# Two sums into y put behind the pull of du, and the side stages placed anew

## The chip, the cores and the metric

One core of one Trainium2 chip. Its engines run at the same time and each takes its own instructions in order: TensorE (PE) multiplies matrices, VectorE (DVE), ScalarE (ACT) and GpSimd (POOL) work elementwise, SyncE (SP) issues DMAs. They meet through semaphores. The metric is the device time of one launch in microseconds.

## The reference

128 images of 64 tokens and one class token (65 positions, 64 channels) go through a token mean, a LayerNorm and two branches that are added back. The first is a selective scan (Mamba) with 128 inner channels and 48 states, followed by a Fourier mix; the second a mixture of 8 experts with the best 2 chosen:

```python
h = mean(einsum('bijf,hf->bijh', x, W) + b, -1); h = concat(cls, h)
# scan, for 128 channels d and 48 states n
dA = delta * A;  dB_u = delta * u * Bm
cum = exp(reversed cumsum of dA)
xs = cumsum(dB_u * cum) / (cum + 1e-12)
y = einsum('bldn,bln->bld', xs, Cm) + u * D;  y = y * silu(res)
x = x + y @ w_out
f = relu(ln(x) @ fc1);  F = rfft(f);  mix with Wr, Wi, relu;  irfft;  @ fc2
# experts
p = top2(softmax(tokens @ router));  out = tokens + sum_e p_e * (gelu(tokens @ w1[e]) @ w2[e])
```

All of it is fp32 up to small exact pieces.

## The kernel before, in words

The images go in 8 blocks of 16. An iteration i does the selective scan of block i in 48 steps (n = 0 to 47), each for one group of states, on tiles of 128 x 1024: 16 images of 64 positions. Iteration 0 stands alone, iterations 1 to 6 are a hardware loop of three turns with two iterations in each (`iterations`, L281 and L336: at the end of a turn every engine branches back by itself, so a branch is taken behind iteration 2 and behind iteration 4), and iteration 7 follows. One step is, by engine:

- PE, in steps with n % 3 = 0: the **pull**, which spreads the rows of du over the partitions into PSUM (psDU), for this step and the next two. It waits until DVE is through with the product of the step before.
- DVE: the **product** psX = psDU * Bt (L1010), then the **scan** (L1019) with the decay a.
- ACT: **exp** (L767), which makes the a of the step, then **tanh** (L776), which makes its m; before exp it also copies the ends of an earlier scan.
- POOL: **wz** = xs * Ct (L509), behind the scan, then **m** = m * wz (L516), behind tanh.
- PE adds both into psY over the states: **w(n)**, the sum of wz, and **z(n)**, the sum of m. In step n it issues z(n-3) and then w(n-2).

There are two wz buffers and three m buffers, which gives the waits that matter: wz(n) waits for w(n-2); the scan of n waits until POOL has made wz(n-2); tanh(n) waits for z(n-3). In six steps (7, 15, 23, 31, 39, 47, the **double steps**, `BOTH`) POOL has nothing to do: DVE keeps the scan in PSUM, waits for tanh(n), and does two more products (L1029, L1032); PE then adds one sum only, which is called w, and tanh(n+3) waits for that.

Between these stand some 130 **side stages**: the work of block i+1 ahead of its scan (LayerNorms, conv, softplus, written in `PRE`) and that of block i-1 behind it (`EARLY`, `LATE`: the ends of the scan, projection, spectral part, routing, experts, output). Each has a **place**, a number from 0 to 143 in the table at L60 to L77. `side_work_at` issues a stage on its engine in step place // 3, at the first, second or third spot of the step. For PE the spots are: 0 behind the pull and ahead of z, 1 between z and w, 2 behind w. For DVE: 0 between product and scan, 1 and 2 behind the scan, 2 behind the double step's products. For ACT: 0 ahead of exp, 1 between exp and tanh, 2 behind tanh. For POOL: 0 and 1 between wz and m, 2 behind m. The order on an engine is thus fixed, and a stage whose input isn't there holds up all that is queued behind it on that engine.

Stages spoken of below: `turn` (PE, 32 matmuls that transpose and average the input of the next block), `tail_*` and `yg*` (the last position of the scan, spread over PE, DVE, ACT, POOL), `v*` (softplus: `v1` on PE, `v1_abs` and `v_exp` on ACT, `v0_rnd` and `v1_rnd` on DVE, `v0_err` to `v1_du` on POOL), `f0_b`, `dft0`, `mix0` (spectral part on PE, with `_out` on ACT), `hid*`, `route*`, `pick*`, `gate*`, `acc*` (experts), `fin1` (ACT), `out_turn` (PE) and `out_out` (ACT) at the end of a block.

Of the kernel before, what the change touches and what calls it, by code (L numbers as in the profile page):

```python
# [42 lines left out]
NBLK = NIMG // BI  # L43
# [4 lines left out]
NG, GR = 3, 16  # L48
# [8 lines left out]

EARLY = """yg:1 tail_U:6 tail_A:1 tail_dBu:3 tail_a:7 tail_ax:2 tail_x:2 tail_z:2 tail_y:9 yg_last:11 proj:13 x1:15  # L60
    hx:11 hx_b:17""".split()
PRE = """pads:16 turn:16 h_out:19 ln0_c:19 ln0_s:20 ln0_v:24 ln0_r:23 ln0_d:23 ln0_x:23 ln2_c:26 ln2_s:27 ln2_v:31
    ln2_r:27 ln2_d:27 ln2_a:27 res0:31 res0_t:30 res0_g:30 res1:31 res1_t:33 res1_g:32 cv0_a:35 cv0_b:37
    cv0_t:39 cv0_u:37 cv1_a:40 cv1_b:40 cv1_t:43 cv1_u:41 v0:44 v0_abs:44 v1:48 v1_abs:46 v_exp:46 v0_rnd:45
    v0_err:44 v0_log:44 v0_sum:44 v0_du:44 bc0:50 bc0_out:46 v1_rnd:45 v1_err:45 v1_log:45 v1_sum:47
    v1_du:47 bc1:51 bc1_out:50 bc_keep:51 d_keep:51 dsum:49 du_move:51 s_keep:53 d_last:54""".split()
LATE = """ln3_c:60 ln3_s:61 ln3_v:61 ln3_r:62 ln3_d:62 f0_a:65 f0_b:67 f0_out:67 dft0:69 dft0_out:68 mix0:70
    mix0_out:73 fc20:73 fc20_out:75 f1_a:74 f1_b:75 f1_out:76 dft1:79 dft1_out:77 mix1:79 mix1_out:78
    fc21:79 fc21_out:79 idft:82 hA:83 ln4_c:86 ln4_s:86 ln4_v:88 ln4_r:87 ln4_d:87 logits:90 logits_out:89
    hid0:91 hid0_out:91 route0:95 hid1:91 hid1_out:93 route1:95 hid2:96 hid2_out:95 route2:95 hid3:97  # L70
    hid3_out:97 route3:95 gelu0:97 pair_exp:98 route4:96 route5:96 comb0:99 comb0_out:100 comb1:101
    comb1_out:104 pick0:101 gate0:104 pick1:102 gate1:104 pick2:104 gate2:104 pick3:104 gate3:107 acc0_a:109
    acc0_b:109 fin0:112 hid4:112 hid4_out:114 hid5:118 hid5_out:122 hid6:123 hid6_out:122 hid7:124
    hid7_out:128 gelu1:133 pick4:130 gate4:134 pick5:136 gate5:135 pick6:137 gate6:136 pick7:137 gate7:137
    acc1_a:139 acc1_b:142 fin1:143 out_turn:142 out_out:143""".split()
TURNS = [(name, int(turn)) for name, turn in (entry.split(":") for entry in EARLY + PRE + LATE)]
EARLY, PRE, LATE = ([entry.split(":")[0] for entry in stages] for stages in (EARLY, PRE, LATE))  # L77
STAGES = EARLY + PRE + LATE
LOG_EXP = "natural_log_exp_and_others"
# [21 lines left out]
def build(nc, x, packed, out):  # L101
    with ExitStack() as ctx:
        def sb(name, shape, dt=F32):
            return ctx.enter_context(nc.sbuf_tensor(name, shape, dt))
# [38 lines left out]
        gate2 = sb("gate2", [128, 2, T])  # L143
# [21 lines left out]
        yg = sb("yg", [128, T])  # L165
        x1 = sb("x1", [128, TH])
        hx = sb("hx", [128, TH])
# [12 lines left out]
        def share(who, cols, rows=128):  # L180
            o = used[who]
            used[who] += cols
            assert used[who] <= ROOM, (who, used[who])
            return room[0:rows, o:o + cols]
# [17 lines left out]
        dsum = share("pre", T)  # L202
# [4 lines left out]
        hA = share("post", TH)  # L207
# [56 lines left out]
        def on_pool(n):  # L264
            return n % DST not in BOTH

        def pool_count(i, n):

            return i * ONCE + seen(n) if n >= 0 else i * ONCE + seen(n + DST) - ONCE
# [5 lines left out]
        def both_count(i, n):  # L275
            return i * len(BOTH) + seen_both(n) if n >= 0 else i * len(BOTH) + seen_both(n + DST) - len(BOTH)

        def at_least(eng, name, value):

            if not isinstance(value, int) or value > 0:  # L280
                eng.wait_ge(s[name], value)  # L281
# [34 lines left out]
        def side_work_at(place, work, i, ip, pre, post):  # L316

            for name, turn in TURNS:
                if name in work and turn == place:
                    if name in PRE and pre:
                        work[name](i + 1, 1 - ip)
                    if name not in PRE and post:
                        work[name](i - 1, 1 - ip)

        def side_work_alone(names, work, b, p):
            for name in names:
                if name in work:  # L330
                    work[name](b, p)

        def iterations(eng, iteration):

            iteration(0, 0, True, False)
            with eng.Fori(0, NBLK // 2 - 1) as j:  # L336
                iteration(j * 2 + 1, 1, True, True)
                iteration(j * 2 + 2, 0, True, True)
            iteration(NBLK - 1, 1, False, True)
# [86 lines left out]
        def _(pool):  # L426
# [92 lines left out]

            side_work_alone(PRE, work, 0, 0)  # L520
            iterations(pool, iteration)
            side_work_alone(EARLY + LATE, work, NBLK - 1, 1)

        @block.scalar
        def _(act):
# [257 lines left out]
            for n in (DST - 2, DST - 1):  # L783
                keep_end(n, 1)
            side_work_alone(EARLY + LATE, work, NBLK - 1, 1)

        @block.vector
        def _(dve):
# [248 lines left out]
            iterations(dve, iteration)  # L1037
            side_work_alone(EARLY + LATE, work, NBLK - 1, 1)

        @block.tensor  # L1040
        def _(pe):
            def mm(o, lhsT, rhs, start=True, stop=True):
                return pe.matmul(o, lhsT, rhs, start=start, stop=stop, skip_group_check=True)  # L1043
# [296 lines left out]
            def out_turn(b, p):  # L1340
                pe.wait_ge(s["fin_ready"], b * 2 + 2)
                for e in range(HI):
# [5 lines left out]
                         out_turn=out_turn)  # L1348

            def add_up(n, rhs):  # L1350
                g = n % DST // NG
                for t in range(4):
                    last = mm(psY4[rows(t), g // 4, :], folded(g), rhs[:, t * QM:(t + 1) * QM], start=False, stop=False)
                return last

            def add_w(i, n):
                if on_pool(n):
                    pe.wait_ge(s["w_done"], pool_count(i, n))
                else:
                    pe.wait_ge(s["once_done"], both_count(i, n))  # L1360
                add_up(n, wz[:, n % 2, :] if on_pool(n) else m[:, n % 3, :]).then_inc(s["w_added"], 1)

            def add_z(i, n):
                if on_pool(n):
                    pe.wait_ge(s["z_done"], pool_count(i, n))
                    add_up(n, m[:, n % 3, :]).then_inc(s["z_added"], 1)

            def iteration(i, ip, pre, post):
                pe.wait_ge(s["du_moved"], (i + 1) * 48)
                for n in range(DST):  # L1370
                    N = i * DST + n
                    if n % NG == 0:
                        g = n // NG
                        at_least(pe, "dBu_done", N)
                        for c in range(2):
                            last = pulled(psDU[:, c, :], g, (g // 4 + c) % 4, head(du[:, ip, :])[:, c * HI:(c + 1) * HI, :])
                        last.then_inc(s["du_set"], 1)
                    side_work_at(3 * n, work, i, ip, pre, post)
                    if n >= 3 or post:
                        add_z(i, n - 3)  # L1380
                    side_work_at(3 * n + 1, work, i, ip, pre, post)
                    if n == 2:
                        if post:
                            pe.wait_ge(s["yg_ready"], i)
                        for q in range(4):
                            for t in range(4):
                                mm(psY4[rows(t), q, :], diag(q), head(u[:, :])[:, t * IQ:(t + 1) * IQ, :],
                                   start=q % 2 == 0, stop=False)
                    if n >= 2 or post:
                        add_w(i, n - 2)  # L1390
                    side_work_at(3 * n + 2, work, i, ip, pre, post)

            side_work_alone(PRE, work, 0, 0)
            iterations(pe, iteration)
            for n in range(3):
                add_z(NBLK, n - 3)
                if n < 2:
                    add_w(NBLK, n - 2)
# [73 lines left out]
```

## Time and profile before

| | us |
|---|---|
| median of three runs | 2207.04 |
| lowest and highest | 2204.92, 2223.89 |
| profiled execution, its own time | 2203.98 |
| its span | 2202.2 |
| mean granted TensorE clock | 0.707 of full speed |

In the span PE is busy for 1491.8 us, DVE for 1690.1, ACT for 1390.6 and POOL for 1682.2. Read it as a pipeline that repeats: the product of step 0 starts at 320.1, 573.6, 828.7, 1078.8, 1337.0, 1587.4 and 1836.0 us in iterations 1 to 7, so an iteration takes 249 to 258 us, and the first one 232.

### The profile page before, as it was taken

How to read it: one execution, taken by the hardware profiler on the slowest of the kernel's cores; microseconds unless marked ns; L12 is line 12 of the kernel's file. 1: busy time of each engine (PE TensorE's matmuls, PEld its weight loads, DVE VectorE, ACT ScalarE, POOL GpSimd, SP SyncE). 2: the span in 40 equal slices, each digit the busy share in tenths (PEclk: the TensorE clock that was granted, in tenths of full speed). 3: DMA queues.
4: the chain of work that ended last, by engine and by line, in shares of the span. 5: the costliest groups of instructions: out<-in, count | busy, mean ns of one | idle time of the engine just before them, and what ended most of it. 6: DMA issues, size and time to landing. Idle time of an engine off the chain costs nothing.

```text
span 2202.2 us, 32531 instructions
## 1 busy us (share of the span) xinstructions
PE 1491.8 (68%) x11694; PEld 677.7 (31%) x11694; DVE 1690.1 (77%) x1335; ACT 1390.6 (63%) x1809; POOL 1682.2 (76%) x793
## 2 busy tenths in 40 slices
PE   4375667676866667586776677676776766686674
PEld 3131124242433224242242324232242423142352
DVE  1378987898879887798978887888978888988501
ACT  2376556785577665686677764776667865586422
POOL 0479987987989787896979788797889788996600
PEclk7576557796788667696677767786678857595655
DMA  1623542344423432244423443244424433333000
GB/s 68 166 65 111 130 107 59 99 103 107 98 64 105 115 92 80 81 113 100 102 59 105 107 98 85 66 118 97 113 59 114 108 88 84 78 79 70 14 1 5
DMA packets 66845, 193.31 MB, mean 88 GB/s; under 512 B 14448, under 2 KB 22640, under 8 KB 66416
## 3 DMA queue, kind: packets, MB, share of 16 engines
q1 hardware_dynamic: 61040, 175.11, 32.7%
q10 hardware_dynamic: 5632, 15.98, 2.0%
q8 instruction: 98, 1.61, 0.3%
q14 instruction: 75, 0.61, 0.1%
HBM read 172.96 MB, written 13.84 MB: 85 GB/s over the span
## 4 chain that ended last, share of the span: by engine, by line
PE 25%; DVE 23%; POOL 17%; issue 14%; ACT 12%; ACTq 1%; POOLq 0%; DVEq 0%
PE ps L1043 25%; POOL wz L509 9%; DVE xs L1019 8%; DVE ps L1010 6%; POOL m L516 4%; ACT a L767 3%; DVE ps L1019 2%; ACT m L776 2%; DVE ps L1029 1%; DVE room L898 1%; ACT L561 1%; POOL room L462 1%; ACT ln L563 1%; DVE m L1032 1%; POOL room L446 1%
## 5 line engine op out<-in xcount | busy, mean ns | idle before, releaser
L509 POOL TENSOR_TENSOR wz<-xs,Ct 128x1024 f32<-128x1024 f32 x336 | 735.8, 2190 | 273.6 <-DVE xs L1019 203.8
L1019 DVE TENSOR_TENSOR_SCAN xs<-a,ps 128x1024 f32<-128x1024 f32 x336 | 768.2, 2286 | 113.2 <-ACT a L767 72.4
L516 POOL TENSOR_TENSOR m<-m,wz 128x1024 f32<-128x1024 f32 x336 | 793.2, 2361 | 36.2 <-ACT m L776 4.6
L776 ACT ACTIVATE m<-dsum_t,eps_col,Ahalf 128x1024 f32<-128x1024 f32 x384 | 474.2, 1235 | 299.1 <-PE ps L1043 291.5
L1010 DVE TENSOR_TENSOR ps<-ps,Bt 128x1024 f32<-128x1024 f32 x384 | 472.5, 1231 | 93.5 <-PE ps L1043 76.1
L767 ACT ACTIVATE a<-delta_t,Aneg 128x1008 f32<-128x1008 f32 x384 | 431.2, 1123 | 67.8 <-issue 63.4
L1043 PE MATMUL ps<-m,pack 128*32 128x256 f32 x3072 | 321.6, 510 | 116.8 <-POOL m L516 94.0
L1043 PE MATMUL ps<-wz,pack 128*32 128x256 f32 x2688 | 281.8, 501 | 116.6 <-POOL wz L509 115.5
L1043 PE MATMUL ps<-room,pack 128*32 128x260 f32 (+5 forms) x1056 | 258.7, 592 | 97.4 <-DVE room L841 31.6
L1043 PE MATMUL ps<-du,pack 32*128 32x512 f32 x512 | 200.3, 868 | 158.1 <-DVE ps L1010 133.9
L1043 PEld LDWEIGHTS ps<-m,pack 128*32 128x32 f32 x3072 | 87.1, 130 | 338.0 <-POOL m L516 223.0
L1043 PEld LDWEIGHTS ps<-room,pack 128*32 128x32 f32 (+4 forms) x1056 | 118.2, 215 | 231.5 <-issue 66.8
L1043 PEld LDWEIGHTS ps<-wz,pack 128*32 128x32 f32 x2688 | 70.8, 127 | 286.2 <-POOL wz L509 217.8
L1043 PEld LDWEIGHTS ps<-du,pack 32*128 32x128 f32 x512 | 49.9, 238 | 231.6 <-DVE ps L1010 174.9
L1019 DVE TENSOR_TENSOR_SCAN ps<-a,ps 128x1024 f32<-128x1024 f32 x48 | 110.1, 2294 | 8.7 <-ACT a L767 5.6
L1043 PE MATMUL ps<-room,pick 24*128 24x260 bf16 x128 | 39.0, 406 | 80.5 <-DVE room L898 54.7
L751 ACT ACTIVATE x_end<-xs 128x16 f32<-128x16 f32 x336 | 73.3, 218 | 26.2 <-DVE xs L1019 25.8
L898 DVE TENSOR_TENSOR room<-ps,room 128x520 f32<-128x520 f32 x64 | 44.0, 688 | 42.6 <-PE ps L1043 25.0
L1043 PE MATMUL ps<-pack,room 64*65 64x8 f32 (+2 forms) x640 | 69.8, 262 | 7.9 <-DVE room L861 4.0
L1043 PEld LDWEIGHTS ps<-pack,room 64*65 64x65 f32 (+2 forms) x640 | 65.5, 185 | 25.4 <-ACT room L625 11.0
L1029 DVE SCALAR_TENSOR_TENSOR ps<-m,ps 128x1024 f32<-128x1024 f32 x48 | 59.0, 1229 | 12.6 <-ACT m L776 10.8
L1043 PE MATMUL ps<-tokd,room 128*128 128x128 f32 x256 | 61.9, 406 | 4.7 <-DVE H L818 4.7
(171 smaller groups left out, 1572.3 us busy)
## 6 DMA issues: line engine op xcount, KB each, us to landing
delta_t<-delta_scratch SPq DMA_DIRECT2D x128, 520.0 KB, 4.7
dsum_t<-dsum_scratch SPq DMA_DIRECT2D x128, 520.0 KB, 6.4
Bt<-bc_scratch SPq DMA_DIRECT2D x24, 520.0 KB, 8.0
Ct<-bc_scratch SPq DMA_DIRECT2D x24, 520.0 KB, 7.9
room<-x_dram SPq DMA_DIRECT2D x16, 512.0 KB, 6.2
delta_scratch<-room ACTq DMA_DIRECT2D x8, 520.0 KB, 2.7
dsum_scratch<-room ACTq DMA_DIRECT2D x8, 520.0 KB, 2.9
bc_scratch<-room ACTq DMA_DIRECT2D x8, 390.0 KB, 3.0
```

The source lines that it names most:

```text
L446: pool.tensor_tensor(s_abs[h], s_exp[h], s_abs[h], ALU.subtract).then_inc(s["soft_step"], 1)
L462: pool.tensor_tensor(du_f[:, cols(h)], delta[:, cols(h)], u[:, cols(h)], ALU.mult)\
L509: pool.tensor_tensor(img(wz[:, p, :], GRID), img(xs[:, p, :], GRID), head(Ct[:, ip, n % NG, :]), ALU.mult).then_inc(s["w_done"], 1)
L516: pool.tensor_tensor(m[:, n % 3, :], m[:, n % 3, :], wz[:, p, :], ALU.mult)\
L751: act.activation(x_end[:, p, n, :], xs[:, n % 2, GRID - 1::GRID], ACT.Copy, scale=2.0)\
L767: act.activation(a[:, n % 2, :, 1:GRID], img(delta_t[:, g % 2, :])[:, :, 1:GRID], ACT.Exp, scale=Aneg[:, n:n + 1]).then_inc(s["a_ready"], 1)
L776: act.activation(img(m[:, n % 3, :], GRID), head(dsum_t[:, g % 2, :]), ACT.Tanh, scale=Ahalf[:, n:n + 1], bias=eps_col[:, 3:4]).then_inc(s ...
L898: dve.tensor_tensor(two(hid[:, r % 4, :]), side[:, :, 0:Q], two(hid[:, r % 4, :]), ALU.mult)\
L1010: dve.tensor_tensor(img(flat(psX), GRID), img(flat(psDU), GRID), head(Bt[:, ip, n % NG, :]), ALU.mult)\
L1019: dve.tensor_tensor_scan(to, a[:, p, :, :].rearrange("p e l -> p (e l)"), flat(psX), 0.0, ALU.mult, ALU.add).then_inc(s["x_done"], 1)
L1029: dve.scalar_tensor_tensor(flat(psX), m[:, n % 3, :], 1.0, flat(psX), ALU.add, ALU.mult)\
L1043: return pe.matmul(o, lhsT, rhs, start=start, stop=stop, skip_group_check=True)
```

## The change

In a step with n % 3 = 2, PE no longer issues its two sums. They follow in the next step, behind the pull with which that step begins. The steps with n % 3 of 0 or 1 issue theirs as before, so that a step 3k holds four sums. Step 47 is one of those that issue none: its sums now stand in the next iteration, and behind the loop for the last one. The number of instructions is the same on every engine.

```diff
                         last.then_inc(s["du_set"], 1)
+                        if n or post:
+                            if n >= 4 or post:
+                                add_z(i, n - 4)
+                            add_w(i, n - 3)
                     side_work_at(3 * n, work, i, ip, pre, post)
-                    if n >= 3 or post:
+                    if n % NG < 2 and (n >= 3 or post):
                         add_z(i, n - 3)
                     side_work_at(3 * n + 1, work, i, ip, pre, post)
...
-                    if n >= 2 or post:
+                    if n % NG < 2 and (n >= 2 or post):
                         add_w(i, n - 2)
                     side_work_at(3 * n + 2, work, i, ip, pre, post)
 
             side_work_alone(PRE, work, 0, 0)
             iterations(pe, iteration)
+            add_z(NBLK, -4)
+            add_w(NBLK, -3)
             for n in range(3):
```

Nearly all places in the table change, most by 1 to 4. The ones spoken of below:

| stage (engine) | place before | place after |
|---|---|---|
| tail_ax, tail_x, tail_z (POOL) | 2, 2, 2 | 0, 0, 1 |
| tail_a (ACT), tail_A (DVE) | 7, 1 | 8, 3 |
| turn (PE), h_out (ACT) | 16, 19 | 18, 19 |
| v1 (PE), v1_abs (ACT), v_exp (ACT) | 48, 46, 46 | 46, 47, 47 |
| v0_rnd, v1_rnd (DVE) | 45, 45 | 47, 47 |
| v0_err, v1_err (POOL) | 44, 45 | 44, 44 |
| f0_b, dft0, mix0 (PE) | 67, 69, 70 | 70, 70, 71 |
| f0_out, dft0_out, mix0_out (ACT) | 67, 68, 73 | 67, 69, 71 |
| hid1_out to hid3_out, gelu0, pair_exp (ACT) | 93, 95, 97, 97, 98 | all 96 |
| route0 to route3, route4, route5 (DVE) | 95, 96, 96 | all 96 |
| pick3, acc0_a, acc0_b (PE) | 104, 109, 109 | 108, 110, 112 |
| pick7 (PE), gate7 (DVE) | 137, 137 | 139, 136 |
| acc1_a, acc1_b, out_turn (PE) | 139, 142, 142 | 141, 143, 143 |
| fin1, out_out (ACT) | 143, 143 | 142, 143 |

## Rows read from the trace of the kernel before

**Rows 1.** The page: engines' busy time, and the chain that ended last by engine.

```profile
PE 1491.8 (68%) x11694; PEld 677.7 (31%) x11694; DVE 1690.1 (77%) x1335; ACT 1390.6 (63%) x1809; POOL 1682.2 (76%) x793
...
PE 25%; DVE 23%; POOL 17%; issue 14%; ACT 12%; ACTq 1%; POOLq 0%; DVEq 0%
```

**Rows 2.** Groups by line (busy, mean | idle before, releasers), and one of the waits.

```profile
L516 POOL TENSOR_TENSOR m<-m,wz 128x1024 f32<-128x1024 f32 x336 | 793.2, 2361 | 36.2 <-ACT m L776 4.6
L1019 DVE TENSOR_TENSOR_SCAN xs<-a,ps 128x1024 f32<-128x1024 f32 x336 | 768.2, 2286 | 113.2 <-ACT a L767 72.4 <-POOL wz L509 11.4 <-DVE room L993 2.1
L509 POOL TENSOR_TENSOR wz<-xs,Ct 128x1024 f32<-128x1024 f32 x336 | 735.8, 2190 | 273.6 <-DVE xs L1019 203.8 <-PE ps L1043 45.0 <-ACT m L776 22.5
...
DVE ps L1010 <- PE ps L1043: 76.1, 31, 7.7
```

**Rows 3.** Timeline (start, duration), end of iteration 3, where no branch is taken.

```profile
1070.86 1.23 DVE L1010 TENSOR_TENSOR ps<-ps,Bt 128x1024 f32<-128x1024 f32 x1
...
1074.28 1.24 ACT L776 ACTIVATE m<-dsum_t,eps_col,Ahalf 128x1024 f32<-128x1024 f32 x1 [4.25 <-PE ps L1043]
...
1077.44 1.13 PE L1043 MATMUL ps<-du,pack 32*128 32x512 f32 x4
...
1078.78 1.23 DVE L1010 TENSOR_TENSOR ps<-ps,Bt 128x1024 f32<-128x1024 f32 x1 [0.58 <-PE ps L1043]
```

**Rows 4.** Timeline, end of iteration 2, where the branch is taken.

```profile
819.23 1.23 DVE L1029 SCALAR_TENSOR_TENSOR ps<-m,ps 128x1024 f32<-128x1024 f32 x1 [1.10 <-ACT m L776]
...
819.52 1.09 PE L1343 MATMUL ps<-pack,room 128*65 128x128 f32 x8 [0.61 <-ACT room L619]
...
820.54 0.64 PE L1043 MATMUL ps<-wz,pack 128*32 128x256 f32 x8
...
826.41 2.08 PE L1043 MATMUL ps<-du,pack 32*128 32x512 f32 x4 [5.24 <-issue]
...
828.42 1.08 PE L1043 MATMUL ps<-m,pack 128*32 128x256 f32 x8
...
828.73 1.23 DVE L1010 TENSOR_TENSOR ps<-ps,Bt 128x1024 f32<-128x1024 f32 x1 [7.01 <-PE ps L1043]
```

**Rows 5.** The branch line L336 on two sequencers: least, median, most ns.

```profile
L336 PEldq COMPARE_BRANCH  x3: 83/5696/6398, 819.7 to 1833.5; - x3
...
L336 DVEq COMPARE_BRANCH  x3: 55/63/63, 820.6 to 1834.3; - x3
```

**Rows 6.** Timeline, iteration 3, steps 5 and 6: the stage turn.

```profile
854.05 7.73 PE L1043 MATMUL ps<-tokd,room 128*128 128x128 f32 x32
...
863.46 1.23 DVE L1010 TENSOR_TENSOR ps<-ps,Bt 128x1024 f32<-128x1024 f32 x1 [6.20 <-PE ps L1043]
...
864.05 1.24 ACT L776 ACTIVATE m<-dsum_t,eps_col,Ahalf 128x1024 f32<-128x1024 f32 x1 [1.54 <-PE ps L1043]
```

**Rows 7.** Timeline, iteration 3, POOL around the three tail stages.

```profile
834.86 2.38 POOL L516 TENSOR_TENSOR m<-m,wz 128x1024 f32<-128x1024 f32 x1
...
843.12 2.18 POOL L509 TENSOR_TENSOR wz<-xs,Ct 128x1024 f32<-128x1024 f32 x1
```

**Rows 8.** Timeline, iteration 3, step 15: the rounding, the scan, POOL's first softplus stage.

```profile
913.49 2.12 DVE L887 TENSOR_SCALAR room<-room 128x520 f32<-128x520 f32 x2 [4.07 <-ACT room L674]
915.54 2.28 DVE L1019 TENSOR_TENSOR_SCAN ps<-a,ps 128x1024 f32<-128x1024 f32 x1
...
915.36 1.40 POOL L446 TENSOR_TENSOR room<-room 128x520 f32<-128x520 f32 x1 [0.37 <-DVE room L887]
```

**Rows 9.** Timeline, iteration 3, steps 22 and 23: dft0, the scan of step 23.

```profile
951.76 2.00 PE L1043 MATMUL ps<-pack,room 65*128 65x66 f32 x16
...
955.58 2.30 DVE L1019 TENSOR_TENSOR_SCAN ps<-a,ps 128x1024 f32<-128x1024 f32 x1 [0.30 <-ACT a L767]
```

**Rows 10.** Timeline, iteration 3, step 36: acc0 on PE, then wz on POOL.

```profile
1022.81 6.79 PE L1043 MATMUL ps<-room,pack 128*128 128x260 f32 x24
...
1030.34 2.17 POOL L509 TENSOR_TENSOR wz<-xs,Ct 128x1024 f32<-128x1024 f32 x1 [4.78 <-PE ps L1043]
```

More of the change, by code:

```diff
@@ L55 @@
 ONCE = DST - len(BOTH)
[L60 to L75, printed above, removed]
+EARLY = """yg:3 tail_U:2 tail_A:3 tail_dBu:4 tail_a:8 tail_ax:0 tail_x:0 tail_z:1 tail_y:9 yg_last:12 proj:12 x1:13
+    hx:9 hx_b:16""".split()
@@ new lines @@
+PRE = """pads:17 turn:18 h_out:19 ln0_c:20 ln0_s:25 ln0_v:22 ln0_r:25 ln0_d:25 ln0_x:21 ln2_c:27 ln2_s:27 ln2_v:31
+    ln2_r:31 ln2_d:31 ln2_a:32 res0:33 res0_t:33 res0_g:33 res1:36 res1_t:35 res1_g:34 cv0_a:37 cv0_b:37
+    cv0_t:40 cv0_u:39 cv1_a:42 cv1_b:42 cv1_t:43 cv1_u:42 v0:45 v0_abs:44 v1:46 v1_abs:47 v_exp:47 v0_rnd:47
+    v0_err:44 v0_log:44 v0_sum:44 v0_du:44 bc0:47 bc0_out:48 v1_rnd:47 v1_err:44 v1_log:45 v1_sum:46
+    v1_du:46 bc1:52 bc1_out:50 bc_keep:51 d_keep:52 dsum:49 du_move:52 s_keep:52 d_last:52""".split()
@@ new lines @@
+LATE = """ln3_c:59 ln3_s:59 ln3_v:61 ln3_r:59 ln3_d:62 f0_a:65 f0_b:70 f0_out:67 dft0:70 dft0_out:69 mix0:71
+    mix0_out:71 fc20:74 fc20_out:73 f1_a:78 f1_b:78 f1_out:76 dft1:80 dft1_out:77 mix1:80 mix1_out:79
+    fc21:83 fc21_out:82 idft:85 hA:85 ln4_c:86 ln4_s:87 ln4_v:86 ln4_r:88 ln4_d:88 logits:90 logits_out:90
+    hid0:93 hid0_out:94 route0:96 hid1:96 hid1_out:96 route1:96 hid2:97 hid2_out:96 route2:96 hid3:98
+    hid3_out:96 route3:96 gelu0:96 pair_exp:96 route4:96 route5:96 comb0:100 comb0_out:98 comb1:103
+    comb1_out:102 pick0:103 gate0:102 pick1:105 gate1:103 pick2:106 gate2:106 pick3:108 gate3:108 acc0_a:110
+    acc0_b:112 fin0:113 hid4:112 hid4_out:114 hid5:115 hid5_out:120 hid6:119 hid6_out:121 hid7:120
+    hid7_out:122 gelu1:130 pick4:123 gate4:131 pick5:131 gate5:132 pick6:135 gate6:135 pick7:139 gate7:136
+    acc1_a:141 acc1_b:143 fin1:142 out_turn:143 out_out:143""".split()
```

## The prediction

> **What bounds the kernel now.** I read the page first. Four engines are busy for 63 to 77% of the span and none for all of it; the chain that ended last runs through all of them, PE 25%, DVE 23%, POOL 17% [rows 1]. So this is a pipeline that takes turns in holding itself up. The groups by line come next. POOL's two products take 2190 + 2361 ns, 4.55 us a step, against 3.5 for DVE's product and scan (1.23 and 2.286) [rows 2, 3]; with its 42 steps POOL sets the pace wherever it has work. It doesn't always: it stood idle for 273.6 us ahead of wz, 203.8 of it for DVE's scan and 45.0 for PE's sums, and next to nothing (36.2) ahead of m [rows 2]. What the change is worth is what it does to those 273.6 us. The wait that it aims at is the last row of the group: DVE waited 76.1 us for a pull, 31 times. Only the timeline tells what each wait is made of, and for that I walked iteration 3 through in it.
>
> **The pull goes first.** At an ordinary step the pull comes earlier by two sums, 0.64 us each at the full clock and 1.08 at half [rows 4]. But of the 76.1 us, 6.20 in each iteration is the wait behind `turn`, 7.73 us on PE [rows 6] (8 x 6.2 = 50), and 7.01 more in one branch [rows 4]. Ordinary pulls hold the rest, under 20 us: moving the sums alone can save no more than that.
>
> **Who waits for the moved sums.** tanh(n) of a step with n % 3 = 2 waits for z(n-3), which now stands behind the pull of step n+1, and so behind DVE's product of step n. From the end of that product: pull 1.13, sum 0.64, tanh 1.24 [rows 3, 4], so m is there 3.1 us later, 4.5 at half clock (2.08 + 1.08 + 1.24). POOL wants it after scan and wz, 2.29 + 2.19 = 4.5: hidden, just. exp(n+1) follows at +4.3, where DVE's next scan would go at +3.6; that 0.7 is hidden while POOL, at 3 x 4.55 = 13.7 us for three steps, is slower than DVE, 3 x 3.66 + 0.7. Price 0. If DVE were the slower one, it would be 0.7 to 2.1 us for each of the 16 pulls.
>
> **Step 47 has no cover.** It is a double step with n % 3 = 2: DVE itself waits for tanh(47). Before, tanh(47) began at 1074.28, ahead of out_turn and of the pull (1077.44), and the product of step 0 at 1078.78 [rows 3]. Now z(44) stands behind acc1_b, out_turn and the pull of step 0. Of the sums ahead of that pull w(45) and z(44) go behind it and w(44) goes ahead of acc1_a, so it starts 2.2 earlier, at 1075.2; 1.13 for it and 0.64 for z(44) bring tanh to 1077.1, then 1.24 + 1.23 + 1.22 and gaps of 0.1: product at 1080.9. That is **+2.1** us. POOL idles at this point already, so it lands on the path: 5 ends without a taken branch x 2.1, **+10**.
>
> **Where the branch is taken it costs more.** Before, all engines branched side by side: PE's sequencer was held 5.7 and 6.4 us [rows 5], its pull came 5.24 us after its last sum, and DVE began again 7.01 us after its last product [rows 4]. Now PE branches first, behind out_turn, then does the pull (2.08) and z(44) (1.08); tanh(47) and DVE's two products follow (3.7), and only then does DVE branch, another 6 to 7 us. From out_turn's start, moved 1.6 ahead to 817.9: branch to 824.6, pull and sum to 827.9, tanh and products to 831.6, DVE back at 837.5 against 828.73: +8.8. Bounds: +2.1 if DVE's own branch were free, +10 if everything ran one after the other. I take 8.5, as the gap of 7.01 is the nearest row; twice, **+17**. The Trainium skill gives both ends a rule. "Advanced Engine Details and Errata", section Control Flow Timing, puts a compare-and-branch at about 108 ns, an estimate of +2.1 again at these ends. "Runtime: NRT & Kernel Launch", Instruction fetch mechanics, says a taken branch out of the fetched window stalls for a DMA of the target page; with 5.7 to 6.4 us in the row the trace agrees with that one.
>
> **The side stages**, by the region in which they stand.
> - Steps 0 to 9. The tail stages go ahead of POOL's m(0), but wait for tail_a, now behind tanh(2). Between m(0) and wz(1) lay 843.12 - 834.86 = 8.3 us [rows 7]; by my walk wz(1) comes 3 us later. `turn` now follows the pull, so DVE's 6.20 us go; but z(3) stands behind it, tanh(6) behind that (before at 864.05 [rows 6]) and exp(7) behind tanh(6), so the scan of step 7 comes when it did. The walk ends between -0.8 and +0.6 at wz(9): **0**.
> - Step 15. v0_rnd and v1_rnd went ahead of the scan; they now follow scan (2.28) and both products (2.45), and v_exp follows tanh(15). POOL's eight softplus stages, which began at 915.36 after a wait of 0.37 [rows 8], start 1.1 (the scan and products begin at once, at 909.5, and rounding is done 1.1 later) to 4.6 us (v_exp late too) after that. The lower end of the effect is 0, as DVE has its scan done by then and step 17 waited before. I take **+3** for 7 iterations, **+21**.
> - Steps 22 to 24. f0_b and dft0 now follow w(20); dft0 (2.00) and its copy then stand ahead of exp(23), and the scan of 23, at 955.58 with 0.30 of waiting [rows 9], comes 1.8 later, the double step up to 3.0. Between 0 and 3.0 I take **+1.5**, x 7: **+11**.
> - Steps 32 to 40. acc0, 6.79 us, stood ahead of w(34), for which wz(36) waited 4.78 [rows 10]. It now stands behind it: -4.78. Against that, pair_exp waits behind three hidden copies and gelu0, +2.6 at the scan of 32, and hid4 waits for fin0 ahead of w(35), which gives the rest back by step 40. Between -4.78 and +1.5: **0**.
>
> Sum: 10 + 17 + 21 + 11 = **+59** on the profiled execution's 2203.98, 2263; the median stands 3 above it: **2265 us**. Starts and middles of this walk rest on one iteration and one clock pattern.
>
> **Rivals.**
> - *Forecast: slower by 2 to 4%*, chance 0.60. Its own range 2235 to 2300: ends 20 to 31, step 15 up to 7 x 4.6, step 23 up to 7 x 3.0, steps 32 to 40 up to 7 x 1.5, together +95 at most.
> - *Faster.* PE's long stages no longer stand ahead of what is waited for: turn's 6.20 x 8 = 50 and acc0's 4.78 x 7 = 33 are kept, against +27 at the ends: 2207 - 56 = 2151. It decides at tanh(6) and wz(36): for it speaks that these are the two clearest waits on PE; against it, that tanh(6) still waits for z(3) behind turn. Kept by half (-42, +27) it is 2192; the first with little lost elsewhere, down to 2150, is the case. Chance 0.16.
> - *The same.* The ends' +27 against acc0's -33, and step 15 and 23 at their lower ends: 2201. Chance 0.20, as the places may fit the moved sums better than one iteration shows.
> - *Nothing but the ends:* the regions cancel and only +27 stands, 2234. It lies at the lower edge of the forecast and is counted there.
> - *Well beyond:* PE at half clock, so that 0.7 becomes 2.1 for each pull and DVE falls behind POOL: 16 x 7 x 1.4 = 157 at most, a third of it 52 more, 2317. Against it: the granted clock is 0.71 of full speed as it is. Chance 0.04, with the forecast in the signs.
>
> A measurement of this kernel tells about 1% from no change, 22 us. Faster 0.16, within 1% 0.20, slower 0.64. The range goes from 2185, which takes in most of the same, to 2302.
>
> **What would show it.** At the ends of iterations 2 and 4, DVE's wait ahead of L1010 should be gone and one ahead of L1029 for tanh stand in its place, with PE's pull and sum ahead of it, and 8 to 10 us more between the products of steps 47 and 0. The wait ahead of L1010 in step 6 should vanish and the scan of step 7 wait for exp. POOL should show some us of idle time ahead of its first softplus stage and nearly none ahead of wz(36). If POOL's idle time ahead of wz falls below 273.6, I am wrong on the sign.

## The result, and the profile after

The changed kernel takes **2329.8 us** (2325.9 to 2334.7, four runs) against 2211.8 for the kernel before in the same session: ratio **1.052, interval 1.047 to 1.057**. That is +118 where the sum said +59: slower, as forecast, by twice the amount, and above the range.

The groups by line of the changed kernel (busy, mean | idle before, releaser), and the chain that ended last:

```profile
L509 POOL TENSOR_TENSOR wz<-xs,Ct 128x1024 f32<-128x1024 f32 x336 | 732.4, 2180 | 327.9 <-DVE xs L1019 283.4
L1019 DVE TENSOR_TENSOR_SCAN xs<-a,ps 128x1024 f32<-128x1024 f32 x336 | 768.0, 2286 | 249.8 <-ACT a L767 180.2
L776 ACT ACTIVATE m<-dsum_t,eps_col,Ahalf 128x1024 f32<-128x1024 f32 x384 | 473.9, 1234 | 393.0 <-PE ps L1043 385.6
L1010 DVE TENSOR_TENSOR ps<-ps,Bt 128x1024 f32<-128x1024 f32 x384 | 472.4, 1230 | 44.7 <-PE ps L1043 15.2
...
L1019 DVE TENSOR_TENSOR_SCAN ps<-a,ps 128x1024 f32<-128x1024 f32 x48 | 110.2, 2296 | 41.4 <-ACT a L767 38.8
...
L1029 DVE SCALAR_TENSOR_TENSOR ps<-m,ps 128x1024 f32<-128x1024 f32 x48 | 59.0, 1229 | 41.1 <-ACT m L776 39.5
```

```profile
PE 34%; DVE 29%; ACT 14%; issue 12%; POOL 9%; DMA 1%; ACTq 1%; DVEq 0%; POOLq 0%; SPq 0%
```

Against [rows 1, 2]: every operation takes what it took. The wait that the change aims at is gone: DVE's wait for the pull falls from 76.1 to 15.2 us. What it costs stands two rows above: DVE's scan now waits 180.2 us for exp (72.4 before). POOL's wait for that scan goes from 203.8 to 283.4, while it goes for PE and ACT from 45.0 and 22.5 to less than the row names (32.7 for PE). In the chain POOL falls from 17 to 9%, PE rises from 25 to 34.

Where in an iteration the time went, from the starts of DVE's products in both profiled executions (us over all eight iterations, changed minus before; beside it two runs of the next section, the new places alone and the moved sums alone). The profiled executions took 2204.0 us before and 2325.9, 2289.4 and 2471.2 us, so the second column stands 9 us above that run's median:

| steps | changed | places alone | sums alone |
|---|---|---|---|
| 0 to 6 | -4 | -1 | -12 |
| 6 to 13 | +46 | +27 | +50 |
| 13 to 22 | +21 | +18 | +56 |
| 22 to 25 | +24 | +24 | +31 |
| 25 to 37 | +15 | +15 | +93 |
| 37 to 40 | 0 | +1 | -20 |
| 40 to 47 | +16 | -3 | +33 |
| 47 to 0 | +6 | +4 | +31 |

The mean granted clock of TensorE is 0.710 in the changed kernel and 0.707 before, so the clock has no part in these 118 us. In the places alone it is 0.686, in the sums alone 0.692.

Read the +15 of steps 25 to 37 with care: kernels that change nothing there and take about the time of before show +10 to +16 in it too (the end alone moved 10, turn alone 12, softplus alone 16, all below). The one profiled execution of before was some 10 us quick in these steps.

### The profile page after: what moved, and what is told of

Same layout as the page of the kernel before. It is cut to its first block, busy times and chain, and to the rows that moved or that the text cites. A ratio compares the mean times of both kernels' runs of the same rounds, so it can differ in the third digit from the quotient of the medians.

```text
span 2324.1 us, 32531 instructions
## 1 busy us (share of the span) xinstructions
PE 1497.1 (64%) x11694; PEld 719.1 (31%) x11694; DVE 1667.5 (72%) x1335; ACT 1386.6 (60%) x1809; POOL 1682.6 (72%) x793
## 4 chain that ended last, share of the span: by engine, by line
PE 34%; DVE 29%; ACT 14%; issue 12%; POOL 9%; DMA 1%; ACTq 1%; DVEq 0%; POOLq 0%; SPq 0%
PE ps L1043 34%; DVE xs L1019 12%; DVE ps L1010 6%; ACT a L767 4%; POOL wz L509 3%; ACT m L776 3%; DVE ps L1019 2%; POOL m L516 2%; DVE ps L1029 2%; DVE m L1032 2%; POOL room L446 1%; POOL room L457 1%; POOL room L452 1%; POOL room L462 1%; ACT L561 1%
## 5 line engine op out<-in xcount | busy, mean ns | idle before, releaser
L509 POOL TENSOR_TENSOR wz<-xs,Ct 128x1024 f32<-128x1024 f32 x336 | 732.4, 2180 | 327.9 <-DVE xs L1019 283.4
L1019 DVE TENSOR_TENSOR_SCAN xs<-a,ps 128x1024 f32<-128x1024 f32 x336 | 768.0, 2286 | 249.8 <-ACT a L767 180.2
L1010 DVE TENSOR_TENSOR ps<-ps,Bt 128x1024 f32<-128x1024 f32 x384 | 472.4, 1230 | 44.7 <-PE ps L1043 15.2
L1043 PE MATMUL ps<-du,pack 32*128 32x512 f32 x512 | 226.7, 976 | 267.1 <-DVE ps L1010 247.5
L1043 PE MATMUL ps<-room,pack 128*32 128x260 f32 (+5 forms) x1056 | 242.5, 553 | 123.2 <-DVE room L852 48.7
L1043 PE MATMUL ps<-wz,pack 128*32 128x256 f32 x2688 | 287.6, 511 | 27.6 <-POOL wz L509 27.6
L1043 PEld LDWEIGHTS ps<-du,pack 32*128 32x128 f32 x512 | 56.7, 270 | 334.9 <-DVE ps L1010 296.4
L1043 PEld LDWEIGHTS ps<-wz,pack 128*32 128x32 f32 x2688 | 95.0, 139 | 174.0 <-issue 98.5
L1029 DVE SCALAR_TENSOR_TENSOR ps<-m,ps 128x1024 f32<-128x1024 f32 x48 | 59.0, 1229 | 41.1 <-ACT m L776 39.5
L1043 PE MATMUL ps<-ln,pack 128*128 128x260 f32 x128 | 45.3, 487 | 56.9 <-ACT ln L557 53.8
```

The lines of the kernel that those rows point to most:

```text
L509: pool.tensor_tensor(img(wz[:, p, :], GRID), img(xs[:, p, :], GRID), head(Ct[:, ip, n % NG, :]), ALU.mult).then_inc(s["w_done"], 1)
L1010: dve.tensor_tensor(img(flat(psX), GRID), img(flat(psDU), GRID), head(Bt[:, ip, n % NG, :]), ALU.mult)\
L1019: dve.tensor_tensor_scan(to, a[:, p, :, :].rearrange("p e l -> p (e l)"), flat(psX), 0.0, ALU.mult, ALU.add).then_inc(s["x_done"], 1)
L1029: dve.scalar_tensor_tensor(flat(psX), m[:, n % 3, :], 1.0, flat(psX), ALU.add, ALU.mult)\
```

## Experiments: which half costs, and which sum

**The sums alone, and the places alone.** First run: the change to PE's order, with the table of before (fin1 one place earlier). Second: the new table, with PE's order of before.

```diff
# first run, against the changed kernel: the table of before, and
-    ... out_turn:143 out_out:143
+    ... fin1:142 out_turn:142 out_out:143
# second run, against the changed kernel
-                        if n or post:
-                            if n >= 4 or post:
-                                add_z(i, n - 4)
-                            add_w(i, n - 3)
-                    if n % NG < 2 and (n >= 3 or post):
+                    if n >= 3 or post:
```

> The sums are moved as in the changed kernel, all places are the old ones but fin1's (142 for 143; with 143 fin1 and out_turn would wait for each other across the moved sum). Theory A, the moved sums cost by themselves: tanh of every step with n % 3 = 2 waits behind a pull, exp behind it and DVE's next scan behind that, and over eight steps DVE has no slack to hide it (7 x 3.66 + 6.4 = 32.0 us against POOL's 7 x 4.55 = 31.9), so 16 pulls x 8 x about 0.7 us plus the ends: 2280 to 2330 us. Theory B, the new places cost it: only the ends and little more, 2215 to 2240 us.

> The new places with the sums in their old spots. Theory A: 2200 to 2250 us, the difference of the whole being the sums'. Theory B: 2290 to 2330 us. If the two parts add up, the excess of this run and that of the one with the sums moved alone make 118 us together; if the places were only bad beside the moved sums, less; if they lessened the loss, more.

Sums alone: 2461.6, ratio 1.1125 (1.106 to 1.119), **+248**. Places alone: 2280.4, 1.031 (1.025 to 1.036), **+67**. The first lies far above both theories' ranges, the second between them, nearer to B. The two don't add up: the new places cost 67 by themselves and save 130 of what the moved sums cost. The waits of the first run (engine, line <- who: total, times, longest):

```profile
ACT m L776 <- PE ps L1043: 613.7, 137, 10.4
POOL wz L509 <- DVE xs L1019: 348.8, 60, 18.5
DVE xs L1019 <- ACT a L767: 141.0, 71, 5.4
POOL wz L509 <- PE ps L1043: 138.0, 69, 10.1
```

tanh's wait for PE has doubled from the 291 us of before.

**z or w.** With the old places, only z behind the pull, and only w.

```diff
# third run: w back where it was, z moved
-                            add_w(i, n - 3)
-                    if n % NG < 2 and (n >= 2 or post):
+                    if n >= 2 or post:
# fourth run: z back where it was, w moved
-                                add_z(i, n - 4)
-                    if n % NG < 2 and (n >= 3 or post):
+                    if n >= 3 or post:
```

> Old places (fin1 142); of the two sums of a step with n % 3 = 2 only z, the sum of m, goes behind the pull, w stays. tanh waits for z alone in all but the double steps, so theory A has nearly all the cost of the moved sums here: within 20 us of the run that moves both. Theory B has no cost in it beyond 2240.

> Old places; only w, the sum of wz, goes behind the pull, z stays. Nothing on ACT waits for w but tanh(n+3) of a double step n, and POOL for wz(n+2), which it reaches 4.5 us later. Theory A: 2195 to 2225 us, no loss that can be told from none. If the pull's order against any sum costs (PE's order itself, not tanh), it is as slow as the run with z moved.

z alone: 2454.3, 1.109. w alone: 2217.3, 1.003. It is z, the sum for which tanh waits; w, for which wz(n+2) waits, moves for next to nothing (+4, interval 0 to +13).

**From z over tanh and exp to the scan.** In steps with n % 3 = 2 but 47, ACT issues exp(n+1) ahead of tanh(n): in the run with the sums alone, in the changed kernel, and in the kernel before.

```diff
# ACT, step n with n % 3 = 2, n < 47; the order in words, not lines of the kernel
-    exp(n) ... tanh(n), third-spot stages, first-spot stages of n + 1, exp(n + 1)
+    exp(n) ... third-spot stages, first-spot stages of n + 1, exp(n + 1), tanh(n)
```

So the swap also takes the stages queued between tanh(n) and exp(n+1) out from behind tanh(n).

> The run with the sums moved and the old places, with one thing more: on ACT exp(n+1) goes ahead of tanh(n) in the steps with n % 3 = 2 (not in 47), so DVE's decay no longer waits for the moved z. Theory A1, the path is z, tanh, exp, scan: the waits of the scan for exp (171 us in the run without this) fall to about the 78 of before or less, and the time from 2462 to 2330 to 2390. Theory A2, the path is z, tanh, POOL's m (and wz, which waits behind it) and the double steps' tanh: it stays above 2430, as tanh comes even later here.

> The same swap of exp(n+1) and tanh(n) in the changed kernel itself, whose scans wait 219 us for exp. A1: 2240 to 2290 us, of 2330. A2: 2320 or more.

> The kernel before with exp(n+1) ahead of tanh(n) in steps with n % 3 = 2. Its scans wait 78 us for exp; where that is tanh's wait for z, the swap gives it back: 2180 to 2205. If most of it is side stages ahead of exp: no change within 1%. If tanh, which then comes 1.1 us and some stages later, holds up POOL or the double step of 23: slower by up to 1%.

2301.0, 2314.2 and 2239.0 us. The swap takes 160 of the 248 away from the sums alone, more than A1 had (2330 to 2390), and POOL's wait for the scan halves from 348.8 to 176.3. By steps (both profiled executions, 180 us apart) it takes two paths away. In steps 6, 18, 36, 42 and 45 it saves 77: there the scan waited for exp(n+1) behind tanh(n) (3.24 us in step 18 of iteration 3) and now goes at once. That is the path z, tanh, exp, scan. In steps 20 and 32 it saves 79: there DVE waited 5.12 us for L573 (ln3_r) and 6.01 us for L738 (pair_exp), stages that ACT had queued behind tanh. That is a second path, z, tanh, side stage, DVE, which the last experiment below takes up; the run doesn't part the two by itself. ACT also loads an activation table 102 times instead of 109, which is 9 us of its time.

In the changed kernel the swap saves only 16, which falls between the ranges of A1 and A2, and in the kernel before it costs some 29 (1.013; 1.008 to 1.018). That m then comes later for nothing would explain the latter, but isn't shown.

## Experiments: the end, and the stages

**The end of an iteration.** The changed kernel with the sums of step 47 kept in step 47, and the kernel before with those alone moved.

```diff
# first run, against the changed kernel (w likewise; no sums behind the pull of step 0)
-                    if n % NG < 2 and (n >= 3 or post):
+                    if (n % NG < 2 or n == DST - 1) and (n >= 3 or post):
# second run, against the kernel before (w likewise)
+                        if n == 0 and post:
+                            add_z(i, n - 4)
+                            add_w(i, n - 3)
-                    if n >= 3 or post:
+                    if n < DST - 1 and (n >= 3 or post):
```

> The changed kernel with step 47 as before: its two sums are issued in it and don't move behind the branch and the next pull. My prediction had 27 us at the ends: 2300 us. The trace after shows 8.4 us more than before for the way from the product of step 40 to that of step 0 at the two ends with a branch, and 1.4 to 3 at the others, gates included: then 2310 to 2325.

> The kernel before with the two sums of step 47 alone moved behind the next pull, and so behind the branch (fin1 one place earlier). My sum for the ends: +27, 2238. By the run of the changed kernel that kept them in step 47: +39, 2250. By its timeline of the ends alone (-0.5 for five, +2.7 and +3.9 for two): +4, 2215.

Taken back, the end gives 39 (2290.7, ratio 1.032), more than either number expected. Put into the kernel before it costs 23 (2233.7, 1.009; interval 1.005 to 1.013), for the 27 of my sum. The end of iteration 3 in that second run (start, duration):

```profile
1083.39 1.23 DVE L1010 TENSOR_TENSOR ps<-ps,Bt 128x1024 f32<-128x1024 f32 x1
...
1092.04 1.23 DVE L1029 SCALAR_TENSOR_TENSOR ps<-m,ps 128x1024 f32<-128x1024 f32 x1 [4.80 <-ACT m L776]
1093.30 1.22 DVE L1032 TENSOR_TENSOR m<-ps,Ct 128x1024 f32<-128x1024 f32 x1
1094.63 1.23 DVE L1010 TENSOR_TENSOR ps<-ps,Bt 128x1024 f32<-128x1024 f32 x1
```

From product to product 11.2 us against 7.9 in [rows 3], with the wait ahead of L1029 that I described: +3.3 where I had +2.1. At the ends with the branch it is +5.7 and +6.0 where I had +8.8.

**The groups of stages.** The new places with PE's old order, and one group after another back at the places of before: softplus (v0 to d_last), the middle (ln3_c to fin0, steps 19 to 37), early (yg to cv1_u, steps 0 to 14), early and middle together; and the softplus places alone put into the kernel before. Two of them as an example:

```diff
# softplus alone, against the kernel before
-    ... v0:44 v0_abs:44 v1:48 v1_abs:46 v_exp:46 v0_rnd:45
+    ... v0:45 v0_abs:44 v1:46 v1_abs:47 v_exp:47 v0_rnd:47
# middle back, against the new places
-LATE = """ln3_c:59 ln3_s:59 ln3_v:61 ln3_r:59 ln3_d:62 ...
+LATE = """ln3_c:60 ln3_s:61 ln3_v:61 ln3_r:62 ln3_d:62 ...
```

> The run with the new places alone (2280 us, +67), with the 25 stages of softplus, B and C and their DMAs (v0 to d_last, steps 14 to 17) back at their old places. The profile of that run against before has +19 us between steps 16 and 18, +29 between 18 and 22 and -30 between 13 and 16. If these are this group's: about 2260. If the -30 is the catching up after the conv stages' loss ahead of them and not this group's: 2230 to 2245. My sum had 21 us here.

> The run with the new places alone, with the stages from ln3_c to fin0 (steps 19 to 37: spectral part, routing, experts 0 to 3) back at their old places. The profile has +24 us between steps 22 and 25, +28 at step 32, +6 between, -19 in steps 33 to 37, and some of the +29 of steps 18 to 22: 40 to 50 us less, 2230 to 2240. My sum had 11 us here, as I set the routing's loss off against acc0's gain.

> The places alone (sums as before), with all stages ahead of v0 (yg to cv1_u, steps 0 to 14) back at their old places. The places alone took 2280, the softplus stages had no part in it and the stages of steps 19 to 37 had 21. Theory (the early stages cost what is left): 2230 to 2240. Rival (the regions give back to each other, no group holds the cost): 2265 to 2285.

> The same with ln3_c to fin0 (steps 19 to 37) back at their old places too, so that only v0 to d_last and hid4 to out_out are new. If the two groups add up: 2210 to 2220, the time before. If something stays behind, it lies in steps 38 to 47 (hid5 to gate7, acc1, fin1): 2230 or more.

> The kernel before with v0 to d_last alone at their new places. My sum priced them at +21: 2232. Theory from the runs with two groups taken back (+24 with these and the last stages new, regions 13 to 32 hold all of it): 2230 to 2240, while the same stages cost nothing once the middle stages are new. Rival (the last stages, hid5 to out_out, hold the 24): 2215 or less.

| new places | us | ratio |
|---|---|---|
| all (second run) | 2280.4 | 1.031 |
| all but softplus | 2283.4 | 1.032 |
| all but the middle | 2259.5 | 1.021 |
| all but early | 2275.5 | 1.027 |
| all but early and middle | 2238.6 | 1.011 |
| softplus alone | 2234.6 | 1.008 |

Softplus alone costs **19** (2234.6 - 2215.9; 0.5 to 1.2% by the interval). Of that the trace has 12 in steps 13 to 22. Taking it back from the new table gives nothing (2283.4, where 2230 to 2260 was expected), though steps 13 to 22 get 12 us shorter: the time comes back in other steps. The middle costs 37 on top of it (2275.5 - 2238.6), and 21 when it is the first group taken back (2259.5, where 2230 to 2240 was expected). Early costs 5, and the last stages about 4: what stays behind with early and middle back is softplus, not the steps 38 to 47 that I had named. My theory for early, 45, fell: the region 6 to 13 lost its +27, but more than half of that came back in other regions, and 5 are left in the median. The middle's part lies at the double step 23 (28 of the 37; most of the rest at step 20). There, with all new but early (iteration 3):

```profile
985.03 3.51 PE L1043 MATMUL ps<-pack,room 65*128 65x66 f32 x16 [1.12 <-ACT room L625]
...
988.57 0.61 ACT L629 ACTIVATE room<-ps 128x528 f32<-128x528 f32 x1 [2.46 <-PE ps L1043]
...
989.20 1.13 ACT L767 ACTIVATE a<-delta_t,Aneg 128x1008 f32<-128x1008 f32 x1
...
990.36 2.30 DVE L1019 TENSOR_TENSOR_SCAN ps<-a,ps 128x1024 f32<-128x1024 f32 x1 [3.94 <-ACT a L767]
```

dft0 takes 3.51 us at a granted clock of 0.53 (985.0 to 988.6), where it took 2.00 at 1.00 before, its copy stands ahead of exp(23), and the scan of 23 waits 3.94 us where it waited 0.30 [rows 9].

**Two single places.** The kernel before with turn moved behind the pull alone (16 to 18), and with acc0_a and acc0_b at 110, behind w(34).

```diff
-PRE = """pads:16 turn:16 h_out:19 ...        # first run
+PRE = """pads:16 turn:18 h_out:19 ...
-    acc0_a:109 acc0_b:109 ...                # second run
+    acc0_a:110 acc0_b:110 ...
```

> The kernel before with one place changed: turn at 18, behind the pull of step 6 instead of ahead of it. The pull's wait of 6.2 us in each of 8 iterations goes. If tanh(6) and exp(7), which then stand behind turn, give it all back, as I had it: within 6 us of before. If it is kept: 2160 us.

> The kernel before with acc0_a and acc0_b at 110 for 109, so behind w(34) instead of ahead of it. wz(36) waited 4.78 us for that sum in each of 7 iterations. If the wait is only POOL's: 2215 less up to 33, 2182 to 2190. If steps 37 to 40 (tanh(37) for z(34), hid4 for fin0) take it back, as in the kernel with the new places: within 10 us of before.

2215.9 (1.001; 0.999 to 1.004) and 2207.3 (0.998; 0.996 to 1.000). turn's 6.20 us do vanish (-44 over steps 0 to 6) and come back in steps 6 to 8 (+41).

**Why the moved z is dear with the old middle.** The changed kernel with the end kept (2290.7), with the middle at its old places; then the same with ln3_c, ln3_s and ln3_r alone at 59 again.

```diff
# second run, against the first
-LATE = """ln3_c:60 ln3_s:61 ln3_v:61 ln3_r:62 ln3_d:62 ...
+LATE = """ln3_c:59 ln3_s:59 ln3_v:61 ln3_r:59 ln3_d:62 ...
```

> The changed kernel with the sums of step 47 kept in step 47 and ln3_c to fin0 (steps 19 to 37) at their old places. With the sums of step 47 kept and all places new it took 2291. Theory (the places of these stages cost the same 21 with moved sums as without): 2270. Rival (these places are what makes the moved z cheap, and the sums cost 248 with old places): 2330 or more.

> The kernel of the last experiment (sums moved, those of step 47 kept, steps 19 to 37 at old places, 2398) with the three ACT stages ln3_s, ln3_r and the PE stage ln3_c alone at their new place, 59. Theory: at their old places 61 and 62 two of them stand behind tanh(20), which now waits for the moved z(17), and DVE's ln3_d waits for them ahead of the product of step 21 (4.74 us in iteration 3, 3.9 us more for the step in the mean of six iterations). Then 7 x 3.9 = 27 go: 2370. Rival (the middle places help by something else, or the wait moves on to the double step 23): 2388 or more.

Old middle: 2397.7 (1.085), **107 more** than with the new one; without moved sums it is the new middle that costs 21 to 37. The rival is right and my theory wrong. What happens at step 20 (iteration 3 of the first run):

```profile
1015.21 1.23 DVE L1010 TENSOR_TENSOR ps<-ps,Bt 128x1024 f32<-128x1024 f32 x1
...
1019.66 1.24 ACT L776 ACTIVATE m<-dsum_t,eps_col,Ahalf 128x1024 f32<-128x1024 f32 x1 [4.93 <-PE ps L1043]
1020.91 1.28 ACT L561 ACT_TABLE_LOAD   x1
1022.21 0.69 ACT L563 ACTIVATE ln<-ps,eps_col 128x520 f32<-128x520 f32 x1
1022.93 0.61 ACT L573 ACTIVATE ps<-ln 128x520 f32<-128x520 f32 x1
...
1023.58 0.69 DVE L861 TENSOR_TENSOR room<-ln,ps 128x520 f32<-128x520 f32 x1 [4.74 <-ACT ps L573]
1024.19 1.22 DVE L1010 TENSOR_TENSOR ps<-ps,Bt 128x1024 f32<-128x1024 f32 x1
```

And at step 32, where pair_exp (L738, place 98) stands behind tanh(32), and DVE's routing ahead of its scan waits for it:

```profile
1092.43 1.24 ACT L776 ACTIVATE m<-dsum_t,eps_col,Ahalf 128x1024 f32<-128x1024 f32 x1 [5.80 <-PE ps L1043]
1093.69 1.28 ACT L738 ACT_TABLE_LOAD   x1
1094.99 0.22 ACT L738 ACTIVATE room<-room 65x16 f32<-65x16 f32 x1
...
1095.24 0.17 DVE L981 TENSOR_SCALAR room<-room 65x16 f32<-65x16 f32 x1 [6.01 <-ACT room L738]
```

With moved sums tanh(20) and tanh(32) are late, what ACT has queued behind them is late too, and DVE's own queue stands still for it. Of the ln3 stages only ln3_r (place 62; L561 to L573 above) stood behind tanh(20), and not two of them as I had expected: ln3_s at 61 is issued between exp(20) and tanh(20). The new table has ln3_r at 59 and pair_exp at 96, ahead of those tanh. Putting the ln3 stages there gave 2355.1: **-43** for the 27 expected; step 20 falls from 8.98 to 5.02 us in the mean of six iterations, which is the expected part, and the rest comes at step 23 (12.72 to 9.78). The Trainium skill ("Perfetto Trace Analysis", Per-engine timelines) says that "ACT/DVE/GPSIMD are strict FIFO"; by these rows the trace agrees. pair_exp was not tried by itself.

## Why the prediction came out right in sign and wrong in size

| term | predicted | measured |
|---|---|---|
| the 15 other pulls, z behind them | 0 | +10 with the new places (2290.7 - 2280.4) |
| ends of iterations (the 16th pull) | +27 | +39 in the changed kernel, +23 alone |
| softplus, step 15 | +21 | +19 alone |
| middle: steps 22 to 24, 32 to 40 | +11 and 0 | +37 |
| early, steps 0 to 9 | 0 | +5 |
| the last stages | not priced | about +4 |

Each entry is the difference of two runs that follow one another on the way from before to changed, so with 39 for the ends the right column must add up to the whole (114; the 4 that lack to 118 are the sessions' difference in the kernel before). That sum proves nothing. Differences between sessions make each entry uncertain by some 10 us, and since the groups overlap, another order of taking them back gives other shares (the middle 21 when it is taken back first).

**What failed, in short.** In this order 26 of the missing 59 us are the middle's, 12 the ends', 10 the pulls', 9 early's and the last stages'. By the steps of the changed kernel, 46 us lie in steps 6 to 13, where my sum had 0; 24 in steps 22 to 25, where it had 11; 16 in steps 40 to 47, where it had nothing; and only 6 at the ends, where it had 27. Behind this stand three steps of the prediction: "Price 0" for a z behind an ordinary pull, the double step 23 that was taken for an ordinary one, and a walk of the early stages that ended at wz(9). The branch is a mis-sized term besides.

**The pull goes first: right.** The wait for it fell from 76.1 to 15.2 us. The sums alone bring it to 51.8, so they take 24 us off it where I had under 20; the rest goes with the new places, turn's above all.

**"Price 0" for the ordinary pulls: its reason failed, though its term is only 10 us here.** Its condition was that POOL be slower than DVE over three steps. But the steps come in eights, in one of which POOL has nothing and DVE two products more. Over eight steps DVE needs 7 x 3.66 + 6.40 (a double step without waits, as step 39 is in both traces) = 32.0 us, and POOL 7 x 4.55 = 31.9. DVE's lead of an ordinary step is spent at the double one, so that POOL's being slower hides nothing. (Both are least times; by the 249 to 258 us of an iteration eight steps really take about 42. The tie is an estimate from rows, and what shows the loss is the trace.) Step 42 of iteration 3 in the changed kernel, 5.4 us from product to product where it was 3.7:

```profile
1105.81 1.23 DVE L1010 TENSOR_TENSOR ps<-ps,Bt 128x1024 f32<-128x1024 f32 x1
...
1106.41 1.24 ACT L776 ACTIVATE m<-dsum_t,eps_col,Ahalf 128x1024 f32<-128x1024 f32 x1 [4.45 <-PE ps L1043]
...
1107.68 1.12 ACT L767 ACTIVATE a<-delta_t,Aneg 128x1008 f32<-128x1008 f32 x1
...
1108.84 2.29 DVE L1019 TENSOR_TENSOR_SCAN xs<-a,ps 128x1024 f32<-128x1024 f32 x1 [1.79 <-ACT a L767]
```

Against the places alone that is +19 in steps 40 to 47 and +19 in steps 6 to 13. With the end kept, steps 25 to 40 and the end itself give nearly all of it back (16 and 13), which is how 10 come out. With old places the same fault costs some 225 (248 less the 23 of the ends), 138 with the old middle alone (2397.7 - 2259.5): then the late tanh also holds up what stands behind it on ACT. So the price of a moved z hangs on the table, and I had walked it in ordinary steps with nothing behind tanh. The rival "well beyond" named the consequence (DVE falls behind POOL, 2317) with half the clock as its cause, which wasn't needed: the clock is 0.71 as before.

**Step 23 has no cover either.** I wrote that of step 47 alone, but 23 is a double step with n % 3 = 2 as well. In the changed kernel (iteration 3):

```profile
1005.03 2.00 PE L1043 MATMUL ps<-pack,room 65*128 65x66 f32 x16 [1.12 <-ACT room L625]
...
1007.10 1.23 DVE L1010 TENSOR_TENSOR ps<-ps,Bt 128x1024 f32<-128x1024 f32 x1
...
1009.46 1.97 PE L1043 MATMUL ps<-room,pack 128*128 128x264 f32 x4
...
1011.36 1.13 PE L1043 MATMUL ps<-du,pack 32*128 32x512 f32 x4
1012.42 0.64 PE L1043 MATMUL ps<-m,pack 128*32 128x256 f32 x8
...
1013.13 1.24 ACT L776 ACTIVATE m<-dsum_t,eps_col,Ahalf 128x1024 f32<-128x1024 f32 x1 [4.31 <-PE ps L1043]
...
1014.56 1.23 DVE L1029 SCALAR_TENSOR_TENSOR ps<-m,ps 128x1024 f32<-128x1024 f32 x1 [3.20 <-ACT m L776]
```

mix0's matmuls, then pull and z(20), then tanh(23), and DVE stands for 3.20 us. It costs nothing on top of the places alone, as it takes the place of the scan's wait there (3.94 us above): 10.3 us from product to product with moved sums, 10.4 with the places alone, 7.0 before, in the mean of six iterations.

**Steps 22 to 24: right in place, wrong in size.** I took 1.5 of at most 3.0 for each iteration; the region gained 24 over seven, 3.4 each. With the places alone the cause is the one I gave, but dft0 is longer than the 2.00 us of [rows 9] in all but one iteration (3.26 to 3.68, at the lower clock). In the changed kernel dft0 takes 2.00 us in all seven, and the scan of 23 waits 0.52 us in iteration 3; there the gain is tanh(23)'s wait, the path that I had not seen.

**Steps 32 to 40: right.** Steps 25 to 37 cost the same with the old and with the new middle (+14 and +15), and about as much with neither changed, so little or none of it is the table's. acc0 behind w(34) alone is worth nothing that can be told from no change, so [rows 10] had shown a wait, not a loss. POOL has no wait ahead of wz(36) in the changed kernel, as I had written.

**Step 15: right in size, by luck in part.** With these places alone POOL's first softplus stage stands as foreseen behind DVE's products and rounding. It begins 9.05 us after the product of step 15 and no longer 7.17, 1.9 later, inside my 1.1 to 4.6, and its wait grows from 0.37 [rows 8] to 2.22. But DVE's scan waits 2.37 us for exp ahead of it, which I had not seen, and the trace has only 12 of the 19 us in steps 13 to 22:

```profile
930.99 1.41 POOL L446 TENSOR_TENSOR room<-room 128x520 f32<-128x520 f32 x1 [2.22 <-DVE room L887]
```

```profile
925.54 2.30 DVE L1019 TENSOR_TENSOR_SCAN ps<-a,ps 128x1024 f32<-128x1024 f32 x1 [2.37 <-ACT a L767]
```

**Steps 0 to 9: turn's gain given back, as said.** The run with turn alone shows it, and in the changed kernel the scan of step 7 waits for exp, not the product of step 6 for the pull; what my walk missed is the stretch behind it, steps 6 to 13, +46. Of turn's 44 us only 4 are left at step 6, and steps 6 to 8 lose 23. The largest single loss is step 11, +36 (+31 with the places alone, 0 with early back), of which steps 9 and 10 return 11. The two gate stages of the residual branch (L872, places 33 and 34), in step 10 before, now stand in step 11, one ahead of DVE's scan and one behind it, and DVE waits for ACT's tanh of that branch ahead of both, 30.8 us in all for 9.0 before. In iteration 3:

```profile
942.57 0.70 DVE L872 SCALAR_TENSOR_TENSOR gate<-room,ps 128x520 f32<-128x520 f32 x1 [1.58 <-ACT room L599]
...
947.78 0.70 DVE L872 SCALAR_TENSOR_TENSOR gate<-room,ps 128x520 f32<-128x520 f32 x1 [1.78 <-ACT room L599]
```

With early back at its old places steps 6 to 13 lose 1 us instead of 27, but the median falls by 5 only, so most of this loss, too, is made up elsewhere.

**The ends: the mechanism right, the branch mis-sized.** The end of iteration 2, with the branch, in the changed kernel:

```profile
863.91 1.44 PE L1043 MATMUL ps<-du,pack 32*128 32x512 f32 x4 [2.99 <-issue]
...
866.43 1.24 ACT L776 ACTIVATE m<-dsum_t,eps_col,Ahalf 128x1024 f32<-128x1024 f32 x1 [6.65 <-PE ps L1043]
867.71 1.23 DVE L1029 SCALAR_TENSOR_TENSOR ps<-m,ps 128x1024 f32<-128x1024 f32 x1 [4.64 <-ACT m L776]
...
876.36 1.23 DVE L1010 TENSOR_TENSOR ps<-ps,Bt 128x1024 f32<-128x1024 f32 x1 [6.16 <-issue]
...
880.22 2.17 POOL L509 TENSOR_TENSOR wz<-xs,Ct 128x1024 f32<-128x1024 f32 x1 [15.22 <-DVE xs L1019]
```

DVE waits for tanh ahead of L1029, branches only then and stands 6.16 us more, in the order that I gave. But from the product of 47 it takes 17.1 us against 14.5, +2.7 and not +8.8, because out_turn starts 0.6 us after that product and no longer 5.2 (I had moved it by 1.6), and PE's sequencer is held for 3.7 us and not 5.7: PE reaches its branch and leaves it early. Without a branch the end even gains 0.5 us, but for the first (+1.8). So the sign I named, 8 to 10 us more between these products, was wrong, and yet taking the end back gives 39, of which the trace puts 16 at the end itself and 10 in steps 37 to 40. Why those steps move isn't settled.

## What to carry to other kernels

Before pricing an instruction that is moved behind another, take the period of the whole pattern and not of its ordinary step: here DVE and POOL tie at 32.0 and 31.9 us over eight steps, so a delay that looks hidden in three steps need not be. When a wait moves to an engine with a fixed order, list what stands behind the waiting instruction there and who waits for it; ln3_r ahead of tanh(20) instead of behind it, with the two stages before it moved along, was worth 43 us. And a wait in the trace is worth what is late next: turn's 50 and acc0's 33 us of waiting gave nothing when taken away alone.

## What the runs showed of the hardware

Engines that reach a taken branch at different times stand at it one after the other. Before, they reached it within some 1 us of each other and stood side by side, PE 5.24 us, ACT 6.03 and DVE 7.01 (PE and DVE in [rows 4]). In the changed kernel PE stands 2.99 us, and DVE, whose branch comes 9 us after PE's, still stands 6.16 after that. POOL's idle time ahead of wz(0), in which it waits for DVE's scan, grows from 10.78 to 15.22. ACT stands for only 0.61: its sequencer branches at 866.6, while tanh(47) runs and out_out is still to come. This is again the case of the Trainium skill's rule on a taken branch out of the fetched window ("Runtime: NRT & Kernel Launch", Instruction fetch mechanics). That PE stands for a shorter time, 2.99 for 5.24, was not expected. It is so with the last stages at their new places (3.26 and 3.47 us in the places alone, 2.77 and 2.74 with the end kept) and with the end alone moved (2.84 and 2.62). With the softplus stages alone moved (5.11 and 4.86), or w alone (5.40 and 5.36), it stays long. Why isn't settled.
